# Experts' inner rows in transposed form, with the upper matrices loaded per tile into a ring

### What is the reference?

```python
def _L1_ffn_ref(x, gate_w, gate_b, w1, w2, w3):      # w1, w2: 16 x 128 x 256; w3: 16 x 256 x 128
    logits = jnp.einsum('bsd,de->bse', x, gate_w) + gate_b
    probs = jax.nn.softmax(logits, axis=-1)
    top_probs, top_idx = jax.lax.top_k(probs, 2)
    top_probs = top_probs / jnp.sum(top_probs, axis=-1, keepdims=True)
    dispatch = jnp.sum(jax.nn.one_hot(top_idx, n_experts, dtype=x.dtype) * top_probs[..., None], axis=-2)
    h1 = jnp.einsum('bsd,edh->bseh', x, w1)
    h2 = jnp.einsum('bsd,edh->bseh', x, w2)
    hidden = jax.nn.silu(h1) * h2
    expert_out = jnp.einsum('bseh,eho->bseo', hidden, w3)
    return jnp.einsum('bseo,bse->bso', expert_out, dispatch)
...
x = x + _L1_gnn_ref(_layernorm(x, axis=-1), adj, L1_gnn_a)
x = x + _L1_ffn_ref(_layernorm(x, axis=-1)[None], L1_ffn_gate_w, ...)[0]
```

### What does the change do?

The roles in the up product are exchanged: the expert's upper matrices are the stationary operand, in four blocks of 128 columns, and the turned x moves, so that the inner rows come out in transposed form. The turn of the inner rows and the copy behind it are gone; the gate writes straight into what the down product reads, a ring of 3 instead of 2. The upper matrices of all 16 experts are no longer kept in on-chip memory: SyncE reads the tile's expert into a register and loads its two matrices (128 KB each) into a ring of 16, on the semaphore of the tile's rows. The result of the down product moves to the PSUM banks that the turned inner rows had, and two waits of TensorE that went with its old place are dropped.

```diff
--- before.py
+++ after.py
@@ -1378,7 +1378,8 @@
             at[0] += (n + 63) // 64 * 64
             return v_
 
-        w12 = view(mask, 0, [NE, 2 * HID], F32, 4)
+        WR = 16
+        w12 = view(mask, 0, [WR, 2 * HID], F32, 4)
         w3_s = m([NE, 2, D], F32, 4)
         MOST = max(PHASE_TILES)
         iota_t = m([MOST], F32, 4)
@@ -1402,8 +1403,8 @@
         o_s = m([RING, D], F32, 4)
         xT_s = m([2, P], F32, 4)
         sil = m([2, HID], F32, 4)
-        hid = m([2, HID], F32, 4)
-        hidT = m([2, 2, P], F32, 4)
+        HIDS = 3
+        hidT = m([HIDS, 2, P], F32, 4)
         assert at[0] <= 3 * QUARTER
         result = view(mask, 3 * QUARTER, [NB, K, D], F32, 4)
         y_rows = y_d[0:K * N, :].rearrange("(p b k) d -> p b k d", p=P, k=K)
@@ -1437,9 +1438,6 @@
             up_psum = sem4("up_psum")
             sil_ready = sem4("sil_ready")
             hid_ready = sem4("hid_ready")
-            hidT_psum = sem4("hidT_psum")
-            hidT_act = sem4("hidT_act")
-            hidT_dve = sem4("hidT_dve")
             o_psum = sem4("o_psum")
             o_ready = sem4("o_ready")
             y_in = [sem4(f"y_in{i}") for i in range(NG)]
@@ -1455,7 +1453,6 @@
             BEST_AT, INDEX_AT, HOT_AT, RANK_AT, EXP_AT, ALLOT_AT, WEIGH_AT = 24, 25, 26, 27, 28, 30, 29
             LAST = NSUP * NB
             MEAN_TAKE = 24
-            ACT_TURNS = 26
             END_AT = 2 * NB + 30 + GAP + 2
 
             def due(step, off):
@@ -1472,12 +1469,8 @@
             def y_total(i):
                 return 16 * sum(1 for t in range(TILES) if t % RING // OUT_SET == i)
 
-            def hidden_at(n):
-                return ps[:, 4 if n % 2 == 0 else 7, 0:HID]
-
             def out_at(n):
-
-                return ps[:, (n + 1) % 2, P:2 * P]
+                return ps[:, 4 if n % 2 == 0 else 7, 0:D]
 
             LATE_TURN, LATE_TAKE, LATE_SCORE = (11, 12), (12, 13), (13, 14)
             LATE_RANK, LATE_EXP = (16, 19), (17, 19)
@@ -1485,8 +1478,6 @@
             @block.sync
             def _(sp):
                 sp.wait_ge(m_ready, 2 * NB)
-                sp.dma_start(w12[:, :, 0:HID], w1.rearrange("e d h -> d e h")).then_inc(w_in6, 16)
-                sp.dma_start(w12[:, :, HID:2 * HID], w2.rearrange("e d h -> d e h")).then_inc(w_in6, 16)
                 sp.dma_start(w3_s, w3.rearrange("e (c p) o -> p e c o", p=P)).then_inc(w_in6, 16)
                 sp.wait_ge(m_ready, 3 * NB)
                 for t in range(TILES):
@@ -1501,6 +1492,13 @@
                     at_row = sp.value_load(row0[0:1, t:t + 1], min_val=0, max_val=SLOTS_E - P)
                     sp.dma_start(xs[:, t % RING, :], xs_d[bass.ds(at_row, P), :]).then_inc(
                         xs_in[t % RING // IN_SET], 16)
+                    if t >= WR:
+                        sp.wait_ge(up_psum, t - WR + 1)
+                    expert = sp.value_load(eid[0:1, t:t + 1], min_val=0, max_val=NE - 1)
+                    for half, w_d in ((0, w1), (1, w2)):
+                        sp.dma_start(w12[:, t % WR, half * HID:(half + 1) * HID],
+                                     w_d[bass.ds(expert, 1), :, :].rearrange("o d h -> d (o h)")).then_inc(
+                                         xs_in[t % RING // IN_SET], 16)
                 for g in range(NG):
                     sp.wait_ge(summed, g + 1)
                     sp.dma_start(out[g * GR:(g + 1) * GR, :].rearrange("(b p) d -> p b d", p=P),
@@ -1563,13 +1561,6 @@
                         act.wait_ge(hid_ready, n - 1)
                     act.activation(sil[:, n % 2, :], ps[:, 2 + n % 2, 0:HID], ACT.Silu).then_inc(sil_ready, 1)
 
-                def take_hidden(n):
-                    act.wait_ge(hidT_psum, n + 1)
-                    if n >= 2:
-                        act.wait_ge(o_psum, n - 1)
-                    act.activation(hidT[:, n % 2, :, :], hidden_at(n).rearrange("p (c i) -> p c i", c=2),
-                                   ACT.Copy).then_inc(hidT_act, 1)
-
                 def take_out(n):
                     act.wait_ge(o_psum, n + 1)
                     if n >= RING:
@@ -1583,8 +1574,6 @@
                         take_x(step)
                     if 0 <= step - 1 < TILES:
                         silu(step - 1)
-                    if 0 <= step - 2 < ACT_TURNS:
-                        take_hidden(step - 2)
                     if 0 <= step - 3:
                         take_out(step - 3)
                     for n in range(EARLY, NG):
@@ -1702,47 +1691,31 @@
                     experts[n] = values[0]
 
                 def turn_x(n):
-                    pe.wait_ge(xs_in[n % RING // IN_SET], (n // RING + 1) * IN_SET * 16 if n < TILES // 2 * 2
-                               else (n // RING * IN_SET + 1) * 16)
+                    pe.wait_ge(xs_in[n % RING // IN_SET], (n // RING + 1) * IN_SET * 48 if n < TILES // 2 * 2
+                               else (n // RING * IN_SET + 1) * 48)
                     if n >= 2:
                         pe.wait_ge(xsT_ready, n - 1)
-                        if n >= 5:
-                            pe.wait_ge(o_ready, n - 4)
                     pe.transpose(ps[:, n % 2, 0:P], xs[:, n % RING, 0:D], ident[:, :]).then_inc(xsT_psum, 1)
 
-                def up(n, e):
+                def up(n):
                     pe.wait_ge(xsT_ready, n + 1)
                     if n >= 2:
                         pe.wait_ge(hid_ready, n - 1)
-                    pe.matmul(ps[:, 2 + n % 2, :], xT_s[:, n % 2, :],
-                              w12[:, bass.ds(e, 1), :].rearrange("p o n -> p (o n)"),
-                              start=True, stop=True).then_inc(up_psum, 1)
-
-                def hidden_ready(n):
-                    if n < ACT_TURNS:
-                        pe.wait_ge(hidT_act, n + 1)
-                    else:
-                        pe.wait_ge(hidT_dve, n - ACT_TURNS + 1)
-
-                def turn_hidden(n):
+                    for c in range(4):
+                        cut = slice(c * P, (c + 1) * P)
+                        last = pe.matmul(ps[:, 2 + n % 2, cut],
+                                         w12[:, n % WR, cut],
+                                         xT_s[:, n % 2, :], start=True, stop=True)
+                    last.then_inc(up_psum, 1)
+
+                def down(n, e):
                     pe.wait_ge(hid_ready, n + 1)
-                    if n >= 2:
-                        hidden_ready(n - 2)
                     if n == 1:
                         pe.wait_ge(near_s["slot_ready"], EARLY)
-                    for c in range(2):
-                        last = pe.transpose(hidden_at(n)[:, c * P:(c + 1) * P], hid[:, n % 2, c * P:(c + 1) * P],
-                                            ident[:, :])
-                    last.then_inc(hidT_psum, 1)
-
-                def down(n, e):
-                    hidden_ready(n)
-
-                    pe.wait_ge(xsT_ready, min(n + 4, TILES))
                     if n >= 2:
                         pe.wait_ge(o_ready, n - 1)
                     for c in range(2):
-                        last = pe.matmul(out_at(n), hidT[:, n % 2, c, :],
+                        last = pe.matmul(out_at(n), hidT[:, n % HIDS, c, :],
                                          w3_s[:, bass.ds(e, 1), c, :].rearrange("p o n -> p (o n)"),
                                          start=(c == 0), stop=(c == 1))
                     last.then_inc(o_psum, 1)
@@ -1755,13 +1728,11 @@
                     if step == 0:
                         for h in range(SUP):
                             turn(NSUP - 1, h)
-                        pe.wait_ge(w_in6, 48)
+                        pe.wait_ge(w_in6, 16)
                     if step + AHEAD < TILES:
                         load_expert(step + AHEAD)
                     if 0 <= step - 1 < TILES:
-                        up(step - 1, experts[step - 1])
-                    if 0 <= step - 2 < TILES:
-                        turn_hidden(step - 2)
+                        up(step - 1)
                     if 0 <= step - 3:
                         down(step - 3, experts[step - 3])
                     for n in range(EARLY, NG):
@@ -1929,17 +1900,10 @@
 
                 def gate(n):
                     dve.wait_ge(sil_ready, n + 1)
-                    if n >= 2:
-                        dve.wait_ge(hidT_psum, n - 1)
-                    dve.tensor_tensor(hid[:, n % 2, :], sil[:, n % 2, :], ps[:, 2 + n % 2, HID:2 * HID],
-                                      ALU.mult).then_inc(hid_ready, 1)
-
-                def take_hidden(n):
-                    dve.wait_ge(hidT_psum, n + 1)
-                    if n >= 2:
-                        dve.wait_ge(o_psum, n - 1)
-                    dve.tensor_copy(hidT[:, n % 2, :, :], hidden_at(n).rearrange(
-                        "p (c i) -> p c i", c=2)).then_inc(hidT_dve, 1)
+                    if n >= HIDS:
+                        dve.wait_ge(o_psum, n - HIDS + 1)
```

(4 more changed lines are left out.)

### Where does the old version spend its time?

How to read it: one execution, slowest core, us unless ns; L and a number is a source line. 1 busy time by engine, 2 the same in 40 slices (tenths; PEclk the granted TensorE clock), 3 DMA queues, 4 the chain that set the end, 5 groups by cost and what they waited for, 6 DMA issues and landing times. The chain is left out here.

```text
span 1226.0 us, 22847 instructions
## 1 busy us (share of the span) xinstructions
PE 986.6 (80%) x5381; PEld 656.6 (54%) x5381; DVE 1031.2 (84%) x4273; ACT 801.6 (65%) x1360; POOL 470.2 (38%) x419
## 2 busy tenths in 40 slices
PE   2999998377777777777777776799999989998992
PEld 0444443366666666666666666554444434555661
DVE  7878876989999999999999998378989899853444
ACT  3868785467777877777777772456665645674551
POOL 0000000476556655665566560000024150767652
PEclk9999999679999999999999997799999999998996
DMA  7989996999999300000000000000043010123316
GB/s 237 332 330 390 371 384 233 177 204 205 200 201 199 67 0 0 0 0 0 0 0 0 0 0 2 2 1 1 0 150 92 9 40 23 51 80 91 79 49 207
DMA packets 121932, 134.98 MB, mean 110 GB/s; under 512 B 7525, under 2 KB 100329, under 8 KB 121872
## 3 DMA queue, kind: packets, MB, share of 16 engines
q1 hardware_dynamic: 114992, 121.23, 37.9%
q0 software_dynamic: 4576, 8.47, 2.1%
q10 hardware_dynamic: 2304, 4.59, 1.1%
HBM read 85.36 MB, written 49.87 MB: 110 GB/s over the span
## 5 line engine op out<-in xcount | busy, mean ns | idle before, releaser
L736 POOL TENSOR_TENSOR work<-work 128x512 f32<-128x512 f32 x240 | 302.4, 1271 | 206.2 <-ACT work L693 201.4
L777 DVE SCALAR_TENSOR_TENSOR work<-ps,work 128x128 f32<-128x128 f32 x928 | 281.9, 341 | 0.0
L663 PE MATMUL ps<-ident,work 128*128 128x128 f32 x960 | 154.0, 290 | 150.8 <-ACT work L702 147.0
L671 PE MATMUL ps<-wz,work 128*128 128x128 f32 x1920 | 246.7, 281 | 3.3 <-DVE X L793 2.2
L1677 PE MATMUL ps<-work 128*128 128x512 f32 x512 | 234.9, 602 | 16.6 <-DVE work L1913 16.6
L671 PEld LDWEIGHTS ps<-wz,work 128*128 128x128 f32 x1920 | 233.0, 195 | 7.3 <-issue 2.5
L802 DVE BATCH_NORM_STATS2 ps<-work 128x6 f32<-128x128 f32 x960 | 216.2, 286 | 3.7 <-ACT work L702 3.6
L693 ACT ACTIVATE work<-work 128x512 f32<-128x512 f32 x240 | 150.8, 630 | 102.0 <-DVE work L777 80.9
L663 PEld LDWEIGHTS ps<-ident,work 128*128 128x128 f32 x960 | 103.1, 143 | 195.7 <-ACT work L702 113.0
L1542 ACT ACTIVATE work<-mask 128x1024 bf16<-128x1024 int8 x128 | 132.4, 1053 | 81.0 <-DVE work L1913 75.5
L1913 DVE SCALAR_TENSOR_TENSOR work<-work,FF 128x1024 f32<-128x1024 f32 x128 | 163.5, 1281 | 22.3 <-PE ps L1677 19.0
(11 more groups left out here) (266 smaller groups left out, 1143.2 us busy)
## 6 DMA issues: line engine op xcount, KB each, us to landing
work<-in_adj_dram SPq DMA_DIRECT2D x128, 512.0 KB, 6.0
xs_d<-work SPq DMA_DIRECT2D x36, 1040.0 KB, 17.3
mask<-xs_d SPq DMA_DIRECT2D x79, 65.0 KB, 1.8
mask<-in_L_ffn_w_dram SPq DMA_DIRECT2D x2, 2048.0 KB, 11.8
mask<-y_d ACTq DMA_DIRECT2D x8, 512.0 KB, 6.6
out_dram<-X SPq DMA_DIRECT2D x8, 256.0 KB, 6.3
y_d<-mask POOLq DMA_INDIRECT x79
xs_d<-work POOLq DMA_INDIRECT x48, 2.6
```

Source lines behind the costliest of these rows:

```text
L663: last = pe.transpose(ps[:, 4 + g % 2, b * P:(b + 1) * P], sN[:, g % 4, b, :], ident[:, :])
L671: last = pe.matmul(ps[:, g % 4, b * D:(b + 1) * D], sT[:, g % 4, b, :], wz[:, :], start=True, stop=True)
L736: pool.tensor_tensor(hN[:, rows(g), :], hN[:, rows(g), :], tN[:, g % 2, :, :], ALU.add).then_inc(g_ready, 1)
L777: ins = dve.scalar_tensor_tensor(hN[:, g * GB + b, :], ps[:, g % 4, b * D:(b + 1) * D], y, c100, ALU.mult, ALU.add)
```

### How fast was the old version?

| what | before |
|---|---|
| median of 3 runs | 1227.53 us (1226.7 to 1229.28) |
| profiled execution, own time | 1227.76 us |
| its span in the profile | 1226.0 us |
| mean granted TensorE clock | 0.957 |
| TensorE busy | 986.6 us (80%) |
| VectorE busy | 1031.2 us (84%) |
| ScalarE busy | 801.6 us (65%) |
| GpSimd busy | 470.2 us (38%) |
| HBM traffic | 85.36 MB read, 49.87 MB written |

### What did the forecast say?

SyncE's issue was taken to bound the last 47 tiles: 120 us from 1113 to 1233, plus 1.8 us landing and about 4 us chain, puts the last scatter at 1239 against 1203.4: +35.5 us, 1263 us, range 1246 to 1282.

### What happened to the run time?

Change in run time: +4.3%.

The changed kernel takes 1280.36 us (median of 4 runs, 1279.1 to 1283.6) against 1227.5 us before: a ratio of 1.0432 with a 95% interval of 1.0418 to 1.0445, so it is slower by 53 us. The profiled execution has a span of 1278.7 us.

A forecast was written before the change was run, and what follows sets the result against it.

The forecast's parts named there:

- TensorE bounded the tiles before, and would get faster: Experts' tiles: TensorE was the bound at about 1.7 us from tile to tile and could take 1.42 us after.
- SyncE would set the pace: SyncE's queue in the experts' tiles: three transfers and two register loads a tile exceed any engine's 1.4 to 1.7 us.
- The pace was put at 2.55 us: SyncE per tile: 1.13 us before, plus a load (0.72) and two transfers (0.82); 2.4 to 2.7 us, taken as 2.55.
- The first 32 tiles were said to lose little: First 16 tiles' issue is hidden; the second 16 end at 1113, near where the last 47 began before (1111.7).
- The end was taken as one tile's chain: After the last issue at 1233: landing 1.8 us and about 4 us of one tile's chain, last scatter at 1239.
- what follows it would be unchanged: After the last scatter: the rest of the kernel takes as long as before.
- The way to the other side: Experts' tiles: SyncE's address work overlaps so well that it keeps up, giving 1214 us; faster had chance 0.06.
- the gain of 0.22 us: TensorE, per tile: the dropped turn of the inner rows saves 0.22 us, over 63 tiles if SyncE keeps up.

### Why the prediction had the direction and the mechanism, and where its sum fell short

**The main cause.** SyncE's stream of instructions became the bottleneck of the last 47 tiles: two register loads and three transfers a tile take it 2.70 us (median; 2.79 on average), while TensorE needs 1.45 us in the new form and took about 1.7 us in the old. SyncE waited only 0.4 us in all for a free place in the ring of matrices. With the per-tile loading alone, and the product as before, the kernel took 1282.7 us; with the transposed product alone, and the matrices loaded once, 1211.1 us. Before the change it was 1227.5 us and with both parts 1280.4 us. The form of the product alone is worth 16.5 us. The loading costs 69 us on top of the new form and 55 us on top of the old, since it sets about the same end time under either.

**That TensorE bounded the tiles before, and would get faster: right, with a small miss.** The forecast was 1.42 us a tile, with the up product in eight passes of 0.11 us in place of two of 0.43 (the trace records every product of these 32-bit numbers as two passes). Measured were 1.45 us, with 13 passes and 13 weight loads a tile; with the matrices loaded once TensorE ran full at a granted clock of 1.00. The up product took 0.89 us in eight passes with a load each, and 0.86 us in two before, so the added loads cost about 0.03 us a tile: they stayed hidden behind the products. The Trainium skill, TensorE: Matmul & The Clock Gate, section LDWEIGHTS (loading the stationary operand), gives a load's time as its columns divided by 1.2, in ns, which for 128 columns is an estimate of 107 ns. This trace is in keeping with it, since 1.45 us for 13 passes with a load each is 112 ns; but the products alone would take about that long, and the loads' own records, which overlap them, are 143 to 192 ns at the median, so no run here shows the time of a load by itself.

**That SyncE would set the pace: right.** The forecast read it from the kernel before, where SyncE needed 1.13 us for one register load and one transfer. Halving the bytes of the matrices left its pace at 2.70 us and the time at 1278.3 us, so it is the instructions and not the traffic; taking away the second register load, and the instructions that put its address into the transfers, took the pace to 2.06 us and the time to 1246.6 us. The Trainium skill, Trainium Kernel Development and Optimization, section Key Constraints, says that queues of several engines share the 16 DMA engines, and that issuing from several only saves the sequencer's issue time; this case agrees: that issue time is what was short, while the DMA engines were busy 0.49 of their time.

**The pace was put at 2.55 us: this is the term that was mis-sized.** The prediction had 2.4 to 2.7 us and took a value between, as if part of the gaps would not be repeated. They are repeated: one tile of the chain is 0.57 + 0.54 + 0.57 + 1.01 = 2.69 us, and the 1.01 us are the two added transfers, for which the sum had 0.82. The step from 2.55 to 2.69 us is 6.4 us over 47 tiles (126.4 instead of 120). On top, 8 of the 46 distances between the last 47 tiles on SyncE were over 2.8 us, up to 4.12; with the small excesses of the others that is 4.5 us, which the sum had no term for. (The last tile counts 0.8 us less, as only its issue matters.) From the first of the last 47 tiles (1116.4) to the end of the last transfer's issue (1246.6) it took 130.2 us and not 120: 10.2 us of the miss.

**The first 32 tiles were said to lose little: nearly.** The second 16 tiles took 2.87 us each on SyncE, so the last 47 began at 1116.4 and not at 1113: 3.4 us. With the matrices loaded once they began at 1110.9; there GpSimd's scatter of the last rows into the experts' table decides, not SyncE's queue. In the changed kernel this scatter came later too (its last transfer at 1111.0, before at 1108.0), so a faster queue would not have won back all of the 3.4 us.

**The end was taken as one tile's chain: too short.** The prediction gave 1.8 us for the landing and 4 us for a tile. But TensorE does the down product of tile s-3 only after the turn of tile s, and two tiles share a semaphore, so a kernel that waits for data at the turn keeps several tiles back. When the last such wait ended at 1246.9 us, six results were still to be scattered, and from the last issue to the last scatter it was 10.3 us instead of 5.8: 4.5 us. The six went out one after the other from 1250.1 to 1256.9, at 1.27 to 1.45 us each; the last result was ready at 1255.0, so up to 2 us of the end are GpSimd's, which scatters one result after the other. Against this stands 1.3 us, as the prediction read 1203.4 us as the last scatter of before, and it was the last but one (the last began at 1204.65).

Together 10.2 + 3.4 + 4.5 - 1.3 = 16.8 us, which with the forecast 35.5 gives 52.3 us, and the last scatter moved by 52.3. That what follows it would be unchanged held to 0.4 us. So the forecast found two thirds of the change; the time of 1280.4 us lies just inside the range, whose top was 1282. The way to the other side, that SyncE would keep up, would have been 1214 us; with SyncE out of the way it was 1211.1 us. It was thought that the gain of 0.22 us would come over 63 tiles; it came over 47 only, but at some 0.3 us a tile (93.0 us before and 78.4 us then, from their first transfer to the last scatter, is 14.6 us).

**What stays open.** Why single transfers on SyncE take up to 1.39 us, at a median of 0.36, isn't shown. The long distances, in which some register instructions and gaps are longer too, are as frequent with half the bytes (10 over 2.8 us), so the volume of the traffic is not a likely reason. Whether the loss would go if another engine's queue issued the matrices was not run.

### What carries over to other kernels?

A change that makes an operand come from DRAM per tile must be costed on the queue that issues it: count the instructions of one iteration there, with followers and gaps, take their price from a stretch where that queue runs unhindered, and compare the sum with the pace of the busiest engine. Take that price nearly whole: here 0.72 us of instructions taken from a tile shortened it by 0.64 us. When a queue sets the pace of a staggered pipeline, add its whole depth at the end, and not one item.

### What did the runs show of the hardware that had not been expected?

A register load cost as much of SyncE's time as a transfer of 128 KB: 0.57 us from its start to the next instruction's work, of which the load is 0.27 us, against 0.50 us a transfer (1.01 us for two). The Trainium skill, DMA: Bandwidth & Descriptors, section Latency and other measured facts, gives tensor_load, as the load is called in this trace (TENSOR_LOAD), a floor of about 600 ns. The trace comes near that figure, at 0.57 us, if the followers are counted; the load's own record is 0.27 us.

The granted TensorE clock fell now and then when TensorE had to wait. In the changed kernel's timeline the eight passes of the up product took 2.04 us right after a turn that had stood idle for 2.54 us, and 1.06 us in the next tile:

```profile
1240.63 0.48 PE L1698 MATMUL ps<-ident,mask 128*128 128x128 f32 x1 [2.54 <-DMA mask<-in_L_ffn_w_dram]
1241.21 2.04 PE L1706 MATMUL ps<-mask 128*128 128x128 f32 x8
...
1244.01 1.06 PE L1706 MATMUL ps<-mask 128*128 128x128 f32 x8
```

The granted clock from 1241.2 to 1243.1 was 0.50, the lower of its two levels (1.2 instead of 2.4 GHz), and the passes took twice as long. Not each such wait did this: after one of 2.38 us (at 1223.9) the granted clock was 1.00 and the eight passes took 1.13 us. Over the last 47 tiles it was 0.88 on average. It cost next to nothing here, as SyncE waited for TensorE 0.4 us in all.
